# Moving the group-norm group sums to the end of each step, in a two-layer attention kernel

## The chip, the cores and the metric

The kernel runs on one core of one Trainium2 chip. A core has TensorE for matrix products (PE in the profile; its weight loads are shown apart, as PEld), VectorE (DVE), ScalarE (ACT), GpSimd (POOL), and SyncE (SP), which here only issues DMAs. The engines run their own instruction queues in order and wait for each other by semaphores. The metric is the device time of one execution in microseconds; the kernel before takes 1363.04 us, the median of three runs (1362.74 to 1365.95).

## What is computed

The input is 32 images of 16 x 16 tokens with 256 channels. Two residual attention layers follow each other; only the first (shifted windows of 8 x 8 tokens, cosine attention with 16 heads) is touched by the change.

```python
x = x + _L0_conv_ref(_gn(x), L0_conv_Wq, L0_conv_Wk, L0_conv_Wv, ...)
x = x + _L1_conv_ref(_gn(x), L1_conv_Wq_lb, ...)

def _gn(v, G=32, eps=1e-05):          # over the pixels and the 8 channels of a group, per image
    m = jnp.mean(g, axis=(1, 2, 4), keepdims=True)
    s = jnp.var(g, axis=(1, 2, 4), keepdims=True)
    return ((g - m) / jnp.sqrt(s + eps)).reshape(v.shape)

# layer 0, inside each window
qn = q / jnp.maximum(jnp.linalg.norm(q, axis=-1, keepdims=True), 1e-12)
kn = k / jnp.maximum(jnp.linalg.norm(k, axis=-1, keepdims=True), 1e-12)
logits = jnp.einsum('bhnd,bhmd->bhnm', qn, kn) * scale
logits = logits + 16.0 * jax.nn.sigmoid(bias)         # masked for shifted windows, then softmax
```

So each image needs one pair of group statistics before it can be normalized and projected, and one norm per token and head before its queries and keys can be scaled.

## The kernel before

Layer 0 is a software pipeline over the images. In step s, each engine does a fixed list of stages, and each stage has a lag: a stage with lag 3 works on image s + 3. So one step holds the scores of image s, the bounds (row maxima for the softmax) of image s + 1, the transposes of q and k of image s + 2, the projection of image s + 3, and the group statistics of image s + 4. The order inside a step is written out by hand as the list that each engine hands to `pipeline`. Steps 4 to 25 are a hardware loop of 11 iterations with two steps each, an even one at the loop's head and an odd one; the steps before and behind are unrolled.

The stages that matter here:

- `groups` (TensorE, line 458): one tiny fp32 product, 8 columns wide, that sums the channel statistics over the groups of 8 channels. It writes columns 512 to 519 of the PSUM tile `psG`, and signals `g_ready`.
- `variances` (VectorE, lines 636, 639, 642): three tiny instructions, each waiting for the one before. The first reads those columns of `psG` and signals the first count of `gn_chain`; the last puts the variances into two columns of `rs`.
- `norms` (VectorE, line 630, twice a step): the squared norms of q and k, from the squares that ScalarE makes (`square`, line 506) of what `project` (line 443) left in `psA`, into the other 64 columns of `rs`.
- `outputs` (VectorE, line 613): scales the attention output of the step by the softmax sums that `spread_sums` (TensorE, line 465) spread out.
- `seeds` and `roots` (VectorE, lines 652 to 688): the inverse square roots of all 66 columns of `rs` at once, by two iterations of 9 instructions in a dependent chain. It signals `newton`, 9 counts an image. Line 688 is the last one.
- `unit_qk` (VectorE, line 703) uses these roots, `turn` (TensorE, line 407) transposes its result.
- `turn_c` (TensorE, line 450) transposes the bounds into `psG`, `copy_c` (ScalarE, line 552) copies them to `ct`, and `scores` (TensorE, line 339, the first stage of the next step) needs `ct`.
- `scores` and `bounds` overwrite all of `psG`, the columns of `groups` too. So `scores` has three waits: `c_out` (for `ct`), `exp_done`, and the first count of `gn_chain` of the last image whose `groups` ran.
- `exponent` (ScalarE, line 522, two halves), then `add_bias` (GpSimd, line 753, two halves), then `sums` (TensorE, line 417). The first half of `add_bias` waits for `newton` as well.

Here and below, the seam of a step is the place between the last stage of one step (`turn_c`) and the first of the next (`scores`).

## Time and profile before

| what | value |
|---|---|
| median of three runs | 1363.04 us |
| the profiled execution: its time | 1363.04 us |
| its span, first to last instruction | 1361.1 us |
| mean granted TensorE clock | 0.971 |
| TensorE busy | 1267.9 us, 93% |
| VectorE busy | 747.6 us, 55% |
| ScalarE busy | 644.4 us, 47% |
| GpSimd busy | 348.2 us, 26% |

Layer 0 takes about the first 590 us, layer 1 the rest. The steady steps of layer 0 last 15.5 to 15.6 us. In the timeline each line begins with the start and the duration in us; the bracket at its end is how long the engine had idled and what released it. The output of an instruction stands left of the arrow, its inputs right of it.

### The profile page before, as it was taken

Reading aid. Unit: us, or ns where it says so; the run is one execution under the profiler, and the core shown is the slowest. Engines: PE = TensorE matmul, PEld = TensorE weight load, DVE = VectorE, ACT = ScalarE, POOL = GpSimd, SP = SyncE. Lnnn points to the kernel's source line nnn. Section 1 sums busy time; section 2 is a strip of 40 time slices with the busy share of each in tenths; the row PEclk is TensorE's granted clock in tenths of the full one; section 3 lists DMA queues with packets and bytes.
Section 4 is the critical chain, followed back from the end, with each engine's and each line's share of the span. In section 5 each row is a group of like instructions: output and inputs, shape, how many; then the busy total and the mean of one; then the engine's idle time right before and its main releaser. Section 6 shows DMA issues by size and latency. Waiting matters only on the chain.

```text
span 1361.1 us, 51638 instructions
## 1 busy us (share of the span) xinstructions
PE 1267.9 (93%) x21788; PEld 918.4 (67%) x21788; DVE 747.6 (55%) x1559; ACT 644.4 (47%) x1115; POOL 348.2 (26%) x336
## 2 busy tenths in 40 slices
PE   6699999999999999759999999999999999999996
PEld 2467667777777777636677777777777777777754
DVE  2567677666777666333545555555555455555531
ACT  2355555556655556303444444444444444444442
POOL 0033333334433334511111111111211111111110
PEclk9699999999999999978999999999999999999998
DMA  2000000000000000010111111111111112111213
GB/s 75 13 19 19 19 23 15 17 18 15 15 19 20 18 4 4 3 34 1 13 37 37 37 35 35 35 35 40 30 42 27 42 27 42 27 42 27 42 29 70
DMA packets 161781, 37.50 MB, mean 28 GB/s; under 512 B 136068, under 2 KB 160918, under 8 KB 161686
## 3 DMA queue, kind: packets, MB, share of 16 engines
q1 hardware_dynamic: 160632, 35.96, 12.1%
q8 instruction: 79, 1.29, 0.4%
q10 hardware_dynamic: 1056, 0.13, 0.1%
q14 instruction: 14, 0.11, 0.0%
HBM read 19.17 MB, written 16.78 MB: 26 GB/s over the span
## 4 chain that ended last, share of the span: by engine, by line
PE 54%; ACT 1%; DVE 0%; DMA 0%; issue 0%
PE psG L972 11%; PE psA L1045 9%; PE psA L1029 7%; PE psG L999 7%; PE psG L1008 6%; PE psA L1057 4%; PE psE L1101 4%; PE psG L984 3%; PE psA L1083 2%; PE psE L1069 1%; PE psE L1093 1%; ACT probs L1127 1%; DVE cm L1178 0%; DMA scratch_heads<-on 0%; DMA rows<-scratch_heads 0%
## 5 line engine op out<-in xcount | busy, mean ns | idle before, releaser
L1178 DVE TENSOR_REDUCE cm<-psG 128x4 f32<-128x1024 f32 (+1 forms) x256 | 245.1, 958 | 317.5 <-PE psG L1008 317.5
L1127 ACT ACTIVATE probs<-psG 128x1024 f32<-128x1024 f32 (+1 forms) x256 | 207.7, 811 | 231.9 <-PE psG L984 231.9
L1230 POOL TENSOR_SCALAR_AFFINE_SELECT probs<-probs 128x1024 f32<-128x1024 f32 x128 | 139.7, 1091 | 611.0 <-ACT probs L1127 611.0
L753 POOL TENSOR_TENSOR probs<-probs,ebias 128x1024 f32<-128x1024 f32 x64 | 149.6, 2359 | 368.3 <-DVE shift L688 256.9
L999 PE MATMUL psG<-stack 32*128 32x256 f32 (+1 forms) x2048 | 237.9, 349 | 5.3 <-DVE cm L1178 4.1
L972 PE MATMUL psG<-stack 32*128 32x512 f32 (+1 forms) x1024 | 235.3, 535 | 7.9 <-ACT probs L1127 7.8
L999 PEld LDWEIGHTS psG<-stack 32*128 32x128 f32 x2048 | 156.0, 185 | 13.1 <-DVE cm L1178 5.2
L443 PE MATMUL psA<-probs,xh 128*128 128x512 f32 x256 | 131.4, 640 | 9.3 <-ACT xh L562 5.3
L1045 PE MATMUL psA<-xh,wqk 128*128 128x256 f32 x512 | 126.4, 392 | 5.8 <-DVE xh L1209 5.8
L696 DVE TENSOR_REDUCE cm<-psG 128x16 f32<-128x1024 f32 x64 | 75.4, 1219 | 100.3 <-PE psG L370 100.3
L972 PEld LDWEIGHTS psG<-stack 32*128 32x128 f32 x1024 | 77.1, 183 | 74.3 <-issue 58.1
L1045 PEld LDWEIGHTS psA<-xh,wqk 128*128 128x128 f32 x512 | 95.5, 197 | 18.4 <-DVE xh L1209 6.5
L1029 PE MATMUL psA<-probs,va 128*32 128x256 f32 (+1 forms) x2048 | 99.8, 337 | 0.0
L522 ACT ACTIVATE probs<-psG 128x1024 f32<-128x1024 f32 x64 | 62.0, 1021 | 70.8 <-PE psG L346 70.8
L984 PE MATMUL psG<-ct,pick 32*128 32x256 bf16 (+1 forms) x1024 | 85.2, 242 | 0.0
L1029 PEld LDWEIGHTS psA<-probs,va 128*32 128x32 f32 x2048 | 58.9, 112 | 37.3 <-issue 16.2
L506 ACT ACTIVATE probs<-psA 128x512 f32<-128x512 f32 x64 | 38.2, 597 | 88.0 <-PE psA L443 88.0
L443 PEld LDWEIGHTS psA<-probs,xh 128*128 128x128 f32 x256 | 45.7, 199 | 45.7 <-issue 33.3
L339 PE MATMUL psG<-stack 32*64 32x64 f32 x4096 | 52.1, 232 | 21.4 <-ACT ct L552 18.2
L382 PE MATMUL psA<-wv,xh 128*64 128x128 f32 x1024 | 67.1, 283 | 4.8 <-issue 4.8
L984 PEld LDWEIGHTS psG<-ct,pick 32*128 32x128 bf16 x1024 | 51.2, 93 | 30.1 <-issue 28.3
L1142 ACT ACTIVATE ots<-psA 128x512 f32<-128x512 f32 x64 | 38.2, 597 | 63.5 <-PE psA L1029 63.5
(137 smaller groups left out, 2017.2 us busy)
## 6 DMA issues: line engine op xcount, KB each, us to landing
X<-in_xr SPq DMA_DIRECT2D x32, 256.0 KB, 2.7
scratch_heads<-on SPq DMA_DIRECT2D x64, 128.0 KB, 3.0
rows<-scratch_heads SPq DMA_DIRECT2D x32, 256.0 KB, 3.1
out<-X SPq DMA_DIRECT2D x32, 256.0 KB, 2.2
probs<-in_wqk SPq DMA_DIRECT2D x1, 512.0 KB, 4.2
wv<-in_wv SPq DMA_DIRECT2D x2, 256.0 KB, 4.4
wqk<-in_wqk SPq DMA_DIRECT2D x1, 512.0 KB, 3.9
probs<-in_wo SPq DMA_DIRECT2D x1, 256.0 KB
```

Source lines behind the costliest of these rows:

```text
L443: last = nc.tensor.matmul(A[t][:], xh[i.k][:, c, t * P:(t + 1) * P], wqk[:, c, :], start=(c == 0), stop=(c == CT - 1))
L696: nc.vector.reduce_max(cm[:, t, :].rearrange("p (r s) -> p r s", s=COL)[:, :, 0:SLOTS], banks.rearrange("p r (s k) -> p r s k", k=WTOK), A ...
L753: nc.gpsimd.tensor_tensor(both, both, bias.unsqueeze(2).to_broadcast([P, 4, WINDOWS, WTOK]), ALU.mult).then_inc(biased, 1)
L972: nc.tensor.matmul(G[:, bank * 512:bank * 512 + 2 * b.size].rearrange("p (e q) -> p e q", e=2), kt[i.k][own_rows(r), o, b.keys_of * P:(b.k ...
L984: last = nc.tensor.matmul(G[:, at:at + b.size], pick[own_rows(r), e, :], ct[o][own_rows(r), b.queries], start=False, stop=True, skip_group ...
L999: nc.tensor.matmul(G[:, at:at + b.size], qm[i.k][own_rows(r), o, e, b.queries_of * P:(b.queries_of + 1) * P], kt[i.k][own_rows(r), o, b.ke ...
L1008: last = nc.tensor.matmul(scores[:, :, b.bound_diagonal:b.bound_diagonal + P], identb[:, :], (below if o else above)[:, :].unsqueeze(1).to ...
L1029: last = nc.tensor.matmul(A[0 if o else 2][COL * c:COL * (c + 1), to:to + b.size], va[i.k][:, b.keys_of, TILE_HEADS * o + 2 * r + e, :], w ...
L1045: last = nc.tensor.matmul(A[o][:, n * TOKENS:(n + 1) * TOKENS], wqk[:, c, n * CH + o * P:n * CH + (o + 1) * P], xh[i.k][:, c, :], start=(c ...
L1127: nc.scalar.activation(weights[:, at:at + 4 * b.size].rearrange("p (r x) -> p r x", r=2), banks, ACT.Exp).then_inc(exp_done, 1)
L1178: nc.vector.reduce_max(cm[o][:, b.queries_of, :].rearrange("p (r x) -> p r x", x=COL)[:, first:first + 2, 0:2], banks.rearrange("p r (e k) ...
L1230: nc.gpsimd.affine_select(out=diagonal, in_=diagonal, compare_op=ALU.is_ge, fill=0.0, base=0, pattern=[[0, 8], [sign, P]], channel_multipl ...
```

## The change

In the queue of TensorE, `groups` moves from between the two halves of `project` to the end of the step, behind `turn_c`. In the queue of VectorE, `variances` moves from ahead of `norms` to behind `outputs`, directly ahead of `seeds`. In the queue of GpSimd, the first half of `add_bias` no longer waits for `newton`. No instruction that computes is added or removed.

```diff
@@ -465,8 +465,8 @@
             pipeline(pe, images, [(scores, 0), (project_v, 1), (output, -1), (bounds, 1), (turn, 2), (sums, 0), (weigh, 0),
-                                  (lambda i: project(i, 0), 3), (groups, 4), (lambda i: project(i, 1), 3), (spread_sums, 0),
-                                  (turn_c, 1)], LAGS, once=(TABLE_STEP, prepare))
+                                  (lambda i: project(i, 0), 3), (lambda i: project(i, 1), 3), (spread_sums, 0), (turn_c, 1),
+                                  (groups, 4)], LAGS, once=(TABLE_STEP, prepare))
@@ -728,7 +728,7 @@
                                    (invert_sums, 0), (spread_blocks, 0), (stats_next, -1), (stats_first, 5),
-                                   (variances, 4), (lambda i: norms(i, 0), 3), (lambda i: norms(i, 1), 3), (outputs, 0),
+                                   (lambda i: norms(i, 0), 3), (lambda i: norms(i, 1), 3), (outputs, 0), (variances, 4),
                                    (seeds, 4, 1), (roots, 4, 1)], LAGS,
@@ -745,8 +745,6 @@
                 wait(pool, exp_done, i.count(2, part + 1))
-                if part == 0 and i.plus(3).among(images + 1):
-                    wait(pool, newton, i.plus(3).count(NEWTON))
```

TensorE before, from `groups` of step 3 over the head of the hardware loop to the scores of step 4 (L89 rows are waits or register arithmetic for them, L122 is the loop; L443 is `project`, L465 `spread_sums`, L450 `turn_c`):

```order
L458 MATMUL psG<-bn,gavg 128x8 [waits max_done,stats]
L443 MATMUL psA<-probs,xh 128x512 [waits qk_out]
L443 MATMUL psA<-probs,xh 128x512
L465 MATMUL psE<-probs 128x512 [waits rdx_done]
L450 MATMUL psG<-ident,cm 128x128 [waits max_done]
L450 MATMUL psG<-ident,cm 128x128
L122 UNCONDITIONAL_BRANCH
L122 ISA
L89 REGISTER_ALU [waits c_out]
L89 ISA [waits exp_done]
L339 MATMUL psG<-stack 64x64 [waits gn_chain]
```

The same place on TensorE now:

```order
L465 MATMUL psE<-probs 128x512 [waits rdx_done]
L450 MATMUL psG<-ident,cm 128x128 [waits max_done]
L450 MATMUL psG<-ident,cm 128x128
L458 MATMUL psG<-bn,gavg 128x8 [waits max_done,stats]
L122 UNCONDITIONAL_BRANCH
L122 ISA
L89 REGISTER_ALU [waits c_out]
L89 ISA [waits exp_done]
L339 MATMUL psG<-stack 64x64 [waits gn_chain]
```

`groups` now stands directly ahead of the instruction that waits for VectorE to have read its result; that wait is the last of the three, on the first scores matmul itself.

VectorE before, from the statistics of a step to the start of the root chain (L726 is the last of the statistics, L630 `norms`, L613 `outputs`, L652 the first of `seeds`):

```order
L726 SCALAR_TENSOR_TENSOR bn<-bn,mm 128x4
L636 TENSOR_REDUCE gs<-psG 128x4
L639 SCALAR_TENSOR_TENSOR gm<-gs 128x2
L642 SCALAR_TENSOR_TENSOR rs<-gs,gm 128x2
L630 TENSOR_REDUCE rs<-probs 128x32 x2
L613 TENSOR_TENSOR ot<-psE,ot 128x512
L652 SCALAR_TENSOR_TENSOR rs<-rs 128x66
```

And now:

```order
L726 SCALAR_TENSOR_TENSOR bn<-bn,mm 128x4
L630 TENSOR_REDUCE rs<-probs 128x32 x2
L613 TENSOR_TENSOR ot<-psE,ot 128x512
L636 TENSOR_REDUCE gs<-psG 128x4
L639 SCALAR_TENSOR_TENSOR gm<-gs 128x2
L642 SCALAR_TENSOR_TENSOR rs<-gs,gm 128x2
L652 SCALAR_TENSOR_TENSOR rs<-rs 128x66
```

The three instructions of `variances` went past two `norms` and `outputs`, and stand on the chain that leads into `seeds`.

## Rows read from the trace of the kernel before

**Rows 1.** The busiest engine's line on the page: busy us (share of span) xinstructions

```profile
PE 1267.9 (93%) x21788; PEld 918.4 (67%) x21788; DVE 747.6 (55%) x1559; ACT 644.4 (47%) x1115; POOL 348.2 (26%) x336
```

**Rows 2.** Windows of two steps: us, busy (x) of PE, PEld, DVE, ACT, POOL, PEclk, DMA share, GB/s

```profile
219.20:234.80 15.60, 14.92 (x422) 11.34 (x422) 11.27 (x31) 9.24 (x17) 6.35 (x6) 1.00 0.06 17
...
234.80:250.30 15.50, 14.93 (x424) 11.36 (x424) 11.14 (x31) 9.18 (x17) 6.33 (x6) 1.00 0.06 17
```

**Rows 3.** Waits from 35 to 510 us: total us, times, longest us

```profile
POOL probs L753 <- DVE shift L688: 228.3, 17, 76.7
...
PE psG L339 <- ACT ct L552: 16.3, 28, 0.7
...
PEld psE L417 <- POOL probs L753: 5.6, 21, 2.1
...
PE psG L339 <- issue: 2.8, 2, 1.4
```

**Rows 4.** Timeline, weight loads around `groups`: start us, us, engine, line, idle before

```profile
230.56 0.19 PEld L458 LDWEIGHTS psG<-bn,gavg 128*128 128x128 f32 x1 [0.24 <-issue]
...
231.64 0.19 PEld L443 LDWEIGHTS psA<-probs,xh 128*128 128x128 f32 x1 [0.24 <-issue]
```

**Rows 5.** Timeline, the seam ahead of an even step

```profile
233.13 0.60 ACT L506 ACTIVATE probs<-psA 128x512 f32<-128x512 f32 x1 [1.34 <-PE psA L443]
...
233.76 0.69 DVE L630 TENSOR_REDUCE rs<-probs 128x32 f32<-128x512 f32 x1 [0.94 <-ACT probs L506]
...
234.21 0.38 ACT L552 ACTIVATE ct<-psG 128x256 bf16<-128x256 f32 x1 [0.48 <-PE psG L450]
234.36 0.68 DVE L613 TENSOR_TENSOR ot<-psE,ot 128x512 f32<-128x512 f32 x1
...
234.82 0.89 PE L339 MATMUL psG<-stack 32*64 32x64 f32 x65 [0.65 <-ACT ct L552]
234.96 0.22 DVE L652 SCALAR_TENSOR_TENSOR rs<-rs 128x66 f32<-128x66 f32 x1
```

**Rows 6.** Timeline, seam and first 7 us of an odd step

```profile
219.25 1.53 PE L339 MATMUL psG<-stack 32*64 32x64 f32 x124 [0.55 <-ACT ct L552]
...
219.49 0.22 DVE L652 SCALAR_TENSOR_TENSOR rs<-rs 128x66 f32<-128x66 f32 x1
...
221.15 1.94 ACT L522 ACTIVATE probs<-psG 128x1024 f32<-128x1024 f32 x2 [2.02 <-PE psG L346]
...
222.16 0.15 DVE L688 SCALAR_TENSOR_TENSOR shift<-gs,rs_y 128x2 f32<-128x2 f32 x1
222.34 1.29 DVE L703 TENSOR_TENSOR probs<-psA,rs_y 128x512 f32<-128x512 f32 x2
222.39 4.68 POOL L753 TENSOR_TENSOR probs<-probs,ebias 128x1024 f32<-128x1024 f32 x2 [9.09 <-DVE shift L688]
...
226.22 0.86 PEld L407 LDWEIGHTS psA<-ident,probs 128*128 128x128 f32 x8 [0.20 <-issue]
```

**Rows 7.** Timeline, the seam of an unrolled step (scores of image 28)

```profile
523.50 1.53 PE L339 MATMUL psG<-stack 32*64 32x64 f32 x124 [0.47 <-ACT ct L552]
523.89 0.22 DVE L652 SCALAR_TENSOR_TENSOR rs<-rs 128x66 f32<-128x66 f32 x1
```

**Rows 8.** Timeline, VectorE's first variances and seeds

```profile
23.86 0.17 DVE L636 TENSOR_REDUCE gs<-psG 128x4 f32<-128x8 f32 x1 [9.60 <-PE psG L458]
...
24.45 0.23 DVE L652 SCALAR_TENSOR_TENSOR rs<-rs 128x66 f32<-128x66 f32 x1
```

**Rows 9.** Timeline, TensorE released by VectorE

```profile
66.34 1.29 DVE L703 TENSOR_TENSOR probs<-psA,rs_y 128x512 f32<-128x512 f32 x2
...
67.69 1.54 PE L407 MATMUL psA<-ident,probs 128*128 128x128 f32 x6 [2.40 <-DVE probs L703]
```

**Rows 10.** Timeline, GpSimd released by ScalarE with no `newton` pending (image 31)

```profile
567.44 1.94 ACT L522 ACTIVATE probs<-psG 128x1024 f32<-128x1024 f32 x2 [1.95 <-PE psG L346]
568.54 2.35 POOL L753 TENSOR_TENSOR probs<-probs,ebias 128x1024 f32<-128x1024 f32 x1 [6.24 <-ACT probs L522]
```

## The prediction

> **What bounds the kernel now.** I read the page first, then windows of single steps, the waits of layer 0, and last the timeline around the seam of a step and around the root chain. The page has TensorE busy for 93% of the span [rows 1]. Two neighbouring steps last 15.6 and 15.5 us, and in each TensorE is busy for 14.92 us at full granted clock, while VectorE has 11.3 and GpSimd 6.3 [rows 2]. So layer 0 goes at TensorE's pace, and what I want is every place where TensorE idles in a step. The waits name one that repeats: the scores matmuls wait for ScalarE's `ct`, 28 times, 16.3 us [rows 3]. The wait of `sums` for GpSimd is 5.6 us over 21 times, one of them 2.1 us; the other 20 come to 0.17 us each, no more than the 0.20 us by which the loads of `turn` follow on work that nothing holds up [rows 6]. GpSimd's large idle time behind line 688 (228.3 us) is the idle time of an engine that has spare time. The few long "issue" gaps (2.8 us in two of them) are TensorE waiting for instructions, wherever they fall.
>
> At the seam TensorE has to idle anyway: `turn_c`, then ScalarE's copy (234.21, 0.38 us), then scores at 234.82, an idle time of 0.65 us ahead of an even step [rows 5], 0.55 us ahead of an odd one [rows 6], and 0.47 us in the unrolled steps [rows 7].
>
> **What `groups` gives back.** Around `groups` the weight loads set the pace: its first load is at 230.56 and the third load of the second `project` at 231.64, 1.08 us later [rows 4]. Loads of `project` alone are 0.43 us apart (0.19 busy, 0.24 idle on the same rows), and with `groups` gone these two places would be two such distances apart, 0.86 us. So everything behind `groups` in the step comes 0.22 us earlier. At the seam, `groups` itself costs TensorE nothing, since it falls into the idle time for `ct`.
>
> **What the new wait takes.** Scores must also wait until VectorE has read what `groups` wrote. Before, that read was made long before the seam. Now it stands behind `norms` and `outputs`. Their chain hangs on TensorE: the second `project` ends, ScalarE squares it (233.13, 0.60 us), the second `norms` starts at 233.76, `outputs` at 234.36, 0.60 us later, and the first of `seeds` at 234.96, again 0.60 us later [rows 5]. All of that comes 0.22 us earlier now, and the first of `variances` takes the place that `seeds` had. It lasts 0.17 us [rows 8]. From VectorE's end to TensorE's start I take 0.06 us, the difference between 67.63 (66.34 plus 1.29) and 67.69 in a case where TensorE waited for VectorE [rows 9]. Since 0.17 plus 0.06 less 0.22 is 0.01, the scores start about where `seeds` started before. The delay of a step is thus read directly as the distance from scores to `seeds` in the trace:
>
> - ahead of an even loop step: 234.96 less 234.82, 0.14 us, 11 times: 1.5 us [rows 5];
> - ahead of an odd loop step: 219.49 less 219.25, 0.24 us, 11 times: 2.6 us [rows 6];
> - ahead of the unrolled steps 0 to 3 and 26 to 28: 523.89 less 523.50, 0.39 us, 7 times: 2.7 us [rows 7].
>
> Steps 29 to 31 have no `groups` ahead. The sum is 6.8 us. Nothing in a step absorbs it, as the rest of the step is TensorE work back to back.
>
> How sure the terms are: if TensorE reacted at once and the read started 0.06 us sooner, 29 seams would each be 0.12 us shorter, and the sum 3.3 us. If the release inside the loop took what the `ct` release takes there ahead of an even step (234.59 to 234.82, 0.23 us, against the 0.06 above), 22 seams would be 0.17 us longer, 10.5 us in all. I stay at the low release: the instruction order has the `gn_chain` wait on the matmul itself, behind the register work and the other two waits, so these are over by then.
>
> **What the later `variances` costs further on.** From the first of `variances` to the first of `seeds` it is 0.59 us (23.86 to 24.45) [rows 8], so `seeds` starts 0.37 us behind the start of scores (scores start 0.22 us behind the read), against 0.24 us in an odd step before, and the root chain ends 0.13 us later relative to the scores. `unit_qk` behind it runs from 222.34 to 223.63, and `turn`, which needs it, starts at 226.22 [rows 6]: 2.6 us of cover, so this costs nothing. In the prologue the pipeline is not yet full and the root chain is on the path once, ahead of the first bounds: 0.59 us for `variances` less what `groups` gives back there, 0.3 us.
>
> **What the removed wait gives.** In an odd step the first exponent starts at 221.15, 1.90 us into the step, and the last root instruction at 222.16; `add_bias` starts at 222.39, 3.14 us in [rows 6]. Where no `newton` was pending, `add_bias` came 1.10 us behind the start of the exponent (567.44, 568.54) [rows 10]. So it will start at 3.00 us in, 0.14 us earlier. In the loop that gives TensorE nothing, since `sums` wasn't held up there [rows 3]. In the first step it was: the most that can come back is its 2.1 us, the least the 0.14 us of a usual step, and as the exponent itself bounds most of that wait I take 0.5 us. In the six other unrolled steps `sums` starts right behind GpSimd's end, and I give back 0.5 us for all together, from a possible 0.14 us each.
>
> **The sum.** 6.8 plus 0.3 less 0.5 less 0.5 is 6.1 us, on the profiled execution's 1363.04 us, which is the median as well: 1369.1 us, 0.45% slower. From both ends of the unknown release, and 0.5 us either way for the other terms, the forecast's own range is 1365.1 to 1373.3 us. Two or three long instruction gaps of up to 1.4 us more or less [rows 3] can move it too.
>
> **Rivals.**
>
> *The new wait is over when `ct` is (faster).* If VectorE's read were done before `ct`, scores would start 0.22 us earlier in each of 29 steps, and with the 1.0 us of GpSimd's relief the time would be 1363.0 less 6.4 less 1.0, 1355.6 us. For it speaks only that the read itself needs 0.17 us. Against it, that VectorE starts `outputs` at 234.36 and `ct` is done at 234.59 [rows 5]: the read would have to pass `outputs`, and the queue is in order. Chance 6%.
>
> *The wait costs about what `groups` gives (no change that can be told).* With a net 0.1 us a seam or less it is 1363 to 1367 us. This needs both a fast reaction of TensorE and an `outputs` that lets the next instruction in sooner than it let `seeds`. Chance 18%.
>
> *GpSimd and VectorE get into each other's way (much slower).* The removed wait kept `add_bias` from ever running beside the root chain. Now `add_bias` comes at 3.00 us into the step, and the last root instruction starts at 0.37 plus 2.67 (219.49 to 222.16 [rows 6]), 3.04 us. If that instruction had to stand back behind both halves of `add_bias` (4.68 us), it would end near 7.9 us, `unit_qk` 1.4 us later at 9.3, and `turn`, due at 6.97 us, would come 2.3 us late, in up to 28 steps: 64 us, 1433 us. In half of the steps it is 1401 us. If it stood back for one half alone (2.35 us), it would end at 5.5 and `unit_qk` at 6.9 us, just in time, and the loss is near nothing; so it decides from the second half on. Against it speaks that the two start at the same moment and that the root instruction lasts only 0.15 us. Chance 6%.
>
> The Trainium skill, "SBUF — State Buffer", in its section on the two sides of SBUF, has a rule for just this: a VectorE instruction with two SBUF inputs and a GpSimd instruction that reads SBUF share a port pair, whichever starts first holds it for its whole length, and the other is blocked. The root instructions have two SBUF inputs. No row here has the two engines side by side in this way, since the removed wait excluded it.
>
> *The forecast*, slower by 4.1 to 11 us: chance 70%.
>
> **Chances and range.** About 0.3%, 4.1 us, is what can be told from no change. Faster by more than that: the first rival, 6%. Within it: the second, and a small part of the forecast's spread, 20%. Slower: 74%, the rest of the forecast with the third rival. The range that holds 8 in 10 takes in the forecast's own and most of the second rival: 1364.3 to 1374.5 us.
>
> **What the changed profile would show.** Right: the two `project` stages back to back; behind `turn_c` the two matmuls of `groups`; scores released by line 636 of VectorE instead of by `ct`, with an idle time near 0.9 us; `outputs` followed by line 636 after 0.60 us; steps of 15.7 us both even and odd; `turn` and `bounds` without a new wait; `add_bias` released by the exponent in every step. Wrong: scores still released by `ct`; root instructions of 2 us or more, or a gap ahead of line 688 or 703; a wait of `turn` for line 703. If layer 1, from 590 us on, changed its length, the cause would be one that I don't have.

## The result, and the profile after

The changed kernel takes 1419.7 us (1410.5 to 1425.1) against 1364.5 us of the kernel before, a ratio of 1.038 [1.032, 1.044]. A second measurement gave 1422.0 against 1365.0, 1.042 [1.033, 1.051]. Forecast were 1369.1 us and a range up to 1374.5. So the sign was right and the size wrong by a factor of nine: 55 us instead of 6. The profiled execution of the first measurement fell into a slower state of the chip, so the rows below are of the second one (its own time is 1425.5 us, its span 1423.8 us, 62.7 us above that of before).

From the page of the changed kernel, the busy line that answers to [rows 1]:

```profile
PE 1281.5 (90%) x21788; PEld 934.6 (66%) x21788; DVE 827.6 (58%) x1559; ACT 649.1 (46%) x1115; POOL 348.5 (24%) x336
```

TensorE has as many instructions as before and 13.6 us more busy time (1267.9 before). VectorE has 80.0 us more (747.6 before) with the same 1559 instructions. An engine that does no more work and is busy for 80 us longer is being held up inside its instructions. First the two last root instructions, from the changed kernel's view by line (durations in ns, least, median and most):

```profile
L686 DVE TENSOR_TENSOR rs_y<-rs_y,scale x33: 191/2286/2397, 27.0 to 608.4; 128x32 f32<-128x32 f32 x33
...
L688 DVE SCALAR_TENSOR_TENSOR shift<-gs,rs_y x33: 148/2329/2364, 27.1 to 608.5; 128x2 f32<-128x2 f32 x33
```

Instructions of 0.19 and 0.15 us last 2.3 us in 18 and 17 of their 33 executions, and what they last beyond their usual time is 76.0 of the 80.0 us. The timeline of one odd loop step (start us, us, engine, line, idle before) shows what that does:

```profile
350.77 0.15 DVE L636 TENSOR_REDUCE gs<-psG 128x4 f32<-128x8 f32 x1
...
350.98 1.53 PE L339 MATMUL psG<-stack 32*64 32x64 f32 x124 [0.88 <-DVE gs L636]
...
351.52 0.23 DVE L652 SCALAR_TENSOR_TENSOR rs<-rs 128x66 f32<-128x66 f32 x1 [0.21 <-DVE rs L642]
...
352.88 1.94 ACT L522 ACTIVATE probs<-psG 128x1024 f32<-128x1024 f32 x2 [2.48 <-PE psG L346]
...
353.98 4.67 POOL L751 TENSOR_TENSOR probs<-probs,ebias 128x1024 f32<-128x1024 f32 x2 [13.15 <-ACT probs L522]
354.09 2.29 DVE L686 TENSOR_TENSOR rs_y<-rs_y,scale 128x32 f32<-128x32 f32 x1
...
356.31 2.35 DVE L688 SCALAR_TENSOR_TENSOR shift<-gs,rs_y 128x2 f32<-128x2 f32 x1
...
358.70 1.29 DVE L703 TENSOR_TENSOR probs<-psA,rs_y 128x512 f32<-128x512 f32 x2
...
360.04 1.09 PE L407 MATMUL psA<-ident,probs 128*128 128x128 f32 x8 [2.02 <-DVE probs L703]
...
361.06 1.10 PE L417 MATMUL psE<-probs 128*32 128x64 f32 x64
```

The seam is what was forecast: scores released by line 636, 0.88 us idle. But `add_bias` starts 3.00 us into the step and line 686 at 3.11 us, 0.11 us too late. It ends with the first half of `add_bias`, and line 688 lasts until the end of the second. `unit_qk` (line 703) ends at 359.99, and `turn` starts 9.06 us into the step instead of the 6.97 us before the change [rows 6]. In an even step the margin is much smaller, and the same happens:

```profile
371.85 4.66 POOL L751 TENSOR_TENSOR probs<-probs,ebias 128x1024 f32<-128x1024 f32 x2 [11.56 <-ACT probs L522]
371.86 2.39 DVE L686 TENSOR_TENSOR rs_y<-rs_y,scale 128x32 f32<-128x32 f32 x1
```

This is the outcome of the third rival, to which the prediction gave 6%, but not quite its sequence: the rival had the last root instruction stand back behind both halves, and here two instructions stand back, one behind each half. Both signs that the prediction named for it are there: root instructions of 2 us or more, and a wait of `turn` for line 703.

The waits from 35 to 540 us (total us, times, longest us) have the new releaser in the place of `ct`, and many more waits of `turn` for line 703:

```profile
PE psA L407 <- DVE probs L703: 35.9, 17, 5.6
...
PE psG L339 <- DVE gs L636: 22.1, 24, 1.3
```

In the kernel before, the same stretch has this wait of `turn` only in the prologue (2.4 and 5.6 us; both waits are in the changed kernel's 17 too, as 2.8 and 5.6 us):

```profile
PE psA L407 <- DVE probs L703: 8.0, 2, 5.6
```

One step shows what happens when only one instruction is caught:

```profile
425.68 1.53 PE L339 MATMUL psG<-stack 32*64 32x64 f32 x124 [0.88 <-DVE gs L636]
...
428.80 2.29 DVE L686 TENSOR_TENSOR rs_y<-rs_y,scale 128x32 f32<-128x32 f32 x1
431.00 0.15 DVE L688 SCALAR_TENSOR_TENSOR shift<-gs,rs_y 128x2 f32<-128x2 f32 x1
431.19 1.29 DVE L703 TENSOR_TENSOR probs<-psA,rs_y 128x512 f32<-128x512 f32 x2
...
432.65 1.09 PE L407 MATMUL psA<-ident,probs 128*128 128x128 f32 x8
```

Here line 688 gets through between the halves, and `turn` starts 6.97 us into the step, on time. It takes a second hold-up to cost time, as the rival said.

The windows of three steps of the changed kernel (columns as in [rows 2], which they answer, but one step each):

```profile
351.00:368.80 17.80, 14.90 (x427) 11.39 (x427) 15.62 (x31) 9.48 (x17) 6.31 (x6) 1.00 0.05 15
368.80:388.30 19.50, 16.46 (x422) 12.92 (x422) 15.63 (x30) 9.42 (x17) 6.30 (x6) 0.91 0.05 13
...
425.70:441.40 15.70, 14.82 (x425) 11.38 (x426) 13.39 (x31) 9.25 (x17) 6.37 (x6) 1.00 0.07 20
```

A step that escapes lasts 15.70 us, as forecast. A step that is caught lasts 17.79 us, 2.09 more. About every second of these lasts 19.55 us, with 1.6 us more of TensorE busy time for the same work. In smaller windows and the timeline of that step:

```profile
375.00:378.00 3.00, 0.81 (x56) 0.54 (x45) 2.86 (x4) 1.67 (x5) 3.00 (x5) 1.00 0.00 0
378.00:382.00 4.00, 4.00 (x120) 3.83 (x124) 3.07 (x4) 2.07 (x4) 0.15 (x1) 0.63 0.00 0
```

```profile
379.02 1.93 PE L417 MATMUL psE<-probs 128*32 128x64 f32 x64
...
380.73 1.89 PE L431 MATMUL psA<-probs,vw 128*32 128x64 f32 x64
```

Behind the 2.19 us of idle time ahead of `turn`, the granted clock goes toward its lower level (1.2 GHz, half of the 2.4 GHz), and `sums` and `weigh` take 1.93 and 1.89 us instead of 1.10 and 1.08.

**Where the 62.7 us are.** Taking the starts of scores of images 0 and 31 in both timelines, layer 0's pipeline takes 488.9 us before and 551.7 us after, 62.8 more. What lies ahead (3.1 us more) and behind (3.3 us less) cancels; neither can be told from no change, as two executions of the changed kernel alone have image 0 start at 74.1 and 79.8 us. By steps of the two timelines:

- 13 steps in which `turn` waits in full: 13 times 2.09 is 27.2 us. In 7 of them the clock falls: 7 times 1.77 (19.55 to 19.56 less 17.79) is 12.4 us. Other small differences in these: 1.1 us.
- The seam: 15.70 against 15.52 us in 22 loop steps, 4.0 us, and 1.5 us in the unrolled steps other than the two of the next line.
- The step into the hardware loop and the step out of it: 20.12 and 20.67 us, against 15.89 and 15.82 before. 9.1 us, which no term of the prediction has.
- Loop iterations in which TensorE's instructions are fetched again: 3 (110.97 us for their six steps, 16.8 above clean ones, with a `turn` that is late by 0.39 to 0.97 us in each) against 2 before (71.15 us, 9.1 above): 7.7 us. That instructions are fetched is seen on the DMA queue that carries them (q8): in the step of image 12 of the kernel before, which has such a gap, it moves the four blocks of the line below, in the clean step of image 14 none. TensorE stands in these steps for 1.3 to 2.3 us, released by nothing that the profile shows ("issue").

```profile
q8 instruction: 4, 0.07, 1.4%
```

The sum is 63.0 us, within 0.2 of the whole.

### The profile page after: what moved, and what is told of

It reads as the page before. It is cut to its first block, busy times and chain, and to the rows that moved or that the text cites. A ratio compares the mean times of both kernels' runs of the same rounds, so it can differ in the third digit from the quotient of the medians.

```text
span 1427.8 us, 51609 instructions
## 1 busy us (share of the span) xinstructions
PE 1282.2 (90%) x21788; PEld 933.9 (65%) x21788; DVE 831.6 (58%) x1559; ACT 648.6 (45%) x1115; POOL 348.1 (24%) x336
## 3 DMA queue, kind: packets, MB, share of 16 engines
q8 instruction: 88, 1.44, 0.4%
HBM read 19.17 MB, written 16.78 MB: 25 GB/s over the span
## 4 chain that ended last, share of the span: by engine, by line
PE 52%; ACT 1%; DVE 0%; DMA 0%; issue 0%
PE psG L970 10%; PE psA L1043 8%; PE psA L1027 7%; PE psG L997 7%; PE psG L1006 6%; PE psE L1099 4%; PE psA L1055 4%; PE psG L982 3%; PE psA L1081 2%; PE psE L1067 1%; PE psE L1091 1%; ACT probs L1125 1%; DVE cm L1176 0%; DMA scratch_heads<-on 0%; DMA rows<-scratch_heads 0%
## 5 line engine op out<-in xcount | busy, mean ns | idle before, releaser
L443 PE MATMUL psA<-probs,xh 128*128 128x512 f32 x256 | 121.6, 619 | 9.6 <-ACT xh L562 5.3
L443 PEld LDWEIGHTS psA<-probs,xh 128*128 128x128 f32 x256 | 47.4, 195 | 61.2 <-issue 49.0
L630 DVE TENSOR_REDUCE rs<-probs 128x32 f32<-128x512 f32 x64 | 43.9, 686 | 66.2 <-ACT probs L506 65.9
L339 PEld LDWEIGHTS psG<-stack 32*64 32x64 f32 x4096 | 48.1, 132 | 44.1 <-DVE gs L636 19.4
```

Source lines behind the costliest of these rows:

```text
L339: nc.tensor.matmul(G[e * WTOK:(e + 1) * WTOK, at:at + WTOK], km[i.k][own_rows(r), o, w, e, :], qt[i.k][own_rows(r), o, win(w)], start=(o = ...
L443: last = nc.tensor.matmul(A[t][:], xh[i.k][:, c, t * P:(t + 1) * P], wqk[:, c, :], start=(c == 0), stop=(c == CT - 1))
```

## The experiments

In all, a "clean" step is one with no instruction gap on TensorE and nothing held up.

**1. The wait put back.** The changed kernel with GpSimd's wait again:

```diff
+                if part == 0 and i.plus(3).among(images + 1):
+                    wait(pool, newton, i.plus(3).count(NEWTON))
```

> The changed kernel with the wait of add_bias for newton put back, so only the moves of groups and variances remain. Theory (the loss is GpSimd and VectorE holding each other up once the wait is gone): no root instruction over 0.24 us, scores still released by line 636, steps of 15.7 to 16.0 us. The seams cost 6.8 us, and as the root chain ends about 0.3 us later relative to the scores, add_bias and so sums come some 0.2 us late in 28 steps, 6 us more: 1373 to 1378 us. Rival (the late variances alone put the root chain on the path): near 1420 us, as the changed kernel.

Measured: 1380.1 us, 1.015 [1.009, 1.021]. The timeline at the root chain's end:

```profile
345.93 0.19 DVE L686 TENSOR_TENSOR rs_y<-rs_y,scale 128x32 f32<-128x32 f32 x1
346.04 0.15 DVE L688 SCALAR_TENSOR_TENSOR shift<-gs,rs_y 128x2 f32<-128x2 f32 x1
346.27 2.36 POOL L753 TENSOR_TENSOR probs<-probs,ebias 128x1024 f32<-128x1024 f32 x1 [9.53 <-DVE shift L688]
```

GpSimd starts behind line 688, nothing is held up in any of 33 executions, and about 60% of the loss is gone (3.8% becomes 1.5%). The removal of the wait, together with the move, is the cause of that part. Clean steps are 15.88 us, 0.17 longer than without the wait, as `add_bias` now starts 3.44 us into the step and `sums` after it. The time is 2 us above the expected range. What is left, 1.5% or some 20 us, is more than the seam explains. Experiments 7 to 11 are about that.

**2. The wait gone alone.** The kernel before without GpSimd's wait, and nothing moved:

```diff
-                if part == 0 and i.plus(3).among(images + 1):
-                    wait(pool, newton, i.plus(3).count(NEWTON))
```

> The kernel before with only the wait for newton removed; groups and variances stay where they were. Theory (it is decided by which of the two starts first): in an odd step add_bias would start 3.00 us behind the scores and the last two root instructions at 2.80 and 2.91 us, in an even one at 3.08 and at 2.69 and 2.80 us, so the root chain is through, nothing is held up, and the time is 1361 to 1366 us. In unrolled steps it is 2.94 and 3.05 us against 3.00 and one instruction may be held up, hidden. Rival (removing the wait is by itself enough to lose): over 1390 us.

Measured: 0.999 [0.996, 1.002], no change. In the loop, line 688 starts 0.09 us or more ahead of `add_bias` and lasts 0.15 us, also in the odd steps, where `add_bias` starts 0.06 us before its end: the instruction that starts first isn't held up. In seven of the eight unrolled steps with a root chain line 688 comes second, as the timeline of the last of them shows:

```profile
538.15 0.19 DVE L686 TENSOR_TENSOR rs_y<-rs_y,scale 128x32 f32<-128x32 f32 x1
538.22 2.35 POOL L751 TENSOR_TENSOR probs<-probs,ebias 128x1024 f32<-128x1024 f32 x1 [9.84 <-ACT probs L522]
538.26 2.33 DVE L688 SCALAR_TENSOR_TENSOR shift<-gs,rs_y 128x2 f32<-128x2 f32 x1
```

0.04 us behind GpSimd is enough for a hold-up of 2.2 us, and one half alone costs no time. So the removed wait by itself costs nothing, and the moved `variances` with the wait kept (experiments 1 and 7) cost 1.5%: the removed wait makes the collision possible, and the moved `variances` puts the chain behind `add_bias`.

**3. One input instead of two.** The changed kernel with lines 686 and 688 as reductions of one operand (the scale and the shift are left out of the result):

```diff
-                nc.vector.tensor_tensor(q_part, q_part, scale[:, :].unsqueeze(1).to_broadcast([P, TT, HEADS]),
-                                        ALU.mult).then_inc(newton, 1)
-                nc.vector.scalar_tensor_tensor(out=shift[:, :], in0=gs[:, :, 0], scalar=-1.0, in1=rs_y[:, 64:66],
-                                               op0=ALU.mult, op1=ALU.mult).then_inc(newton, 1)
+                nc.vector.reduce_sum(q_part, q_part.unsqueeze(3), AX_X).then_inc(newton, 1)
+                nc.vector.reduce_sum(shift[:, :], gs[:, :, 0:1], AX_X).then_inc(newton, 1)
```

> The changed kernel with the last two root instructions (lines 686 and 688, two SBUF inputs each) replaced by sums over an axis of length one, which read one tensor of the same size; the logit scale and the mean's part of the shift are left out of the computation. Theory (only an instruction with two SBUF inputs is held up by add_bias): both stay below 0.3 us although add_bias starts beside them, turn waits for nothing, and the time is that of the seams alone, 1367 to 1373 us. Rival (any VectorE access to SBUF is held up, or VectorE as a whole stands still while GpSimd works): 2.3 us each, and 1410 us or more.

The timeline of a loop step of this kernel:

```profile
303.06 4.67 POOL L749 TENSOR_TENSOR probs<-probs,ebias 128x1024 f32<-128x1024 f32 x2 [10.14 <-ACT probs L522]
303.16 0.19 DVE L686 TENSOR_REDUCE rs_y<-rs_y 128x32 f32<-128x32 f32 x1
303.27 0.15 DVE L687 TENSOR_REDUCE shift<-gs 128x2 f32<-128x2 f32 x1
```

They start 0.10 and 0.21 us behind GpSimd's start and aren't held up in any of 33 executions (188 and 146 ns at most). Two operands are a condition of the hold-up. The edit also turns products into reductions, but line 703, a product with one operand in SBUF and one in PSUM, runs beside GpSimd in 56 of its 64 executions in the kernel before and never lasts over 0.69 us. Clean steps are 15.70 us. Yet the time was 1.032 [1.026, 1.038], against the expected recovery: entry and exit of the loop are long here too, and 5 iterations fetch instructions again instead of 3, so that the even step of every second iteration lasts 19.2 to 20.1 us, and the steps beside it 16.4 to 17.3. By time alone this kernel would have spoken against the theory. The durations of the two lines settle it for the hold-up; the expectation for the time, 1367 to 1373 us, was missed.

**4. The same with the wait back,** so the edits of experiments 1 and 3 together.

> The changed kernel with the wait for newton put back and lines 686 and 688 replaced by one-input sums (logit scale and the mean's part of the shift left out). It tells what made the one-input kernel slower than the seams explain: there, loop iterations in which TensorE fetched its instructions again came four times against once with the wait put back. Theory (the fetches follow the timing or the code of these kernels and not the hold-up): I can't say which way; with the same seams and waits as the kernel with the wait put back it should take 1.010 to 1.020 of the time of before. Rival (the replaced instructions themselves cost time): 1.03 as without the wait.

Measured: 1.025 [1.017, 1.033], clean steps 15.86 us, again 5 iterations with refetched instructions. So the loss of experiment 3 is not one of GpSimd and VectorE: with and without the wait these kernels have it.

**5. GpSimd only writes.** The changed kernel where `add_bias` fills its tile with ones and reads nothing (the bias is left out of the result):

```diff
-                wait(pool, exp_done, i.count(2, part + 1))
+                wait_alone(pool, exp_done, i.count(2, part + 1))
...
-                nc.gpsimd.tensor_tensor(both, both, bias.unsqueeze(2).to_broadcast([P, 4, WINDOWS, WTOK]),
-                                        ALU.mult).then_inc(biased, 1)
+                nc.gpsimd.memset(weights[i.k][:, part * 1024:(part + 1) * 1024], 1.0).then_inc(biased, 1)
```

> The changed kernel with each half of add_bias replaced by one fill of the same tile, so that GpSimd only writes SBUF there; the bias is left out and the weights become one. Theory (the hold-up is on the read side): lines 686 and 688 stay at 0.19 and 0.15 us although the fill starts at their time. Rival (any GpSimd access holds them up): they last until the fill ends. The time says little, as a fill is shorter than the product.

The timeline of a loop step:

```profile
317.96 0.19 DVE L686 TENSOR_TENSOR rs_y<-rs_y,scale 128x32 f32<-128x32 f32 x1
317.99 1.86 POOL L751 MEMSET probs<- 128x1024 f32 x2 [10.30 <-ACT probs L522]
318.06 0.15 DVE L688 SCALAR_TENSOR_TENSOR shift<-gs,rs_y 128x2 f32<-128x2 f32 x1
```

Line 688 has two operands and starts while the fill runs, and is not held up (155 ns at most). GpSimd's reading is the other condition. The time of this single execution, 1399.7 us, tells little, for the same reason as in experiment 3.

The Trainium skill, "SBUF — State Buffer", in the section on the two sides of SBUF, says of a VectorE instruction with two SBUF inputs that it competes for a port pair only with a GpSimd instruction that reads SBUF, and that whichever starts first holds the pair for its whole length. The durations of experiments 3, 5 and 2 agree with the three points in turn, with one limit: within 0.02 us the recorded starts don't tell who comes first. In the changed kernel line 686 is held from 0.01 us behind GpSimd's recorded start on (even steps), while in unrolled steps line 688 starts 0.02 us behind it and gets through.

**6. Probes in the kernel before.** A VectorE product of two 2-element operands that nobody needs, put between the halves of `unit_qk`, in the shadow of `add_bias`: once, twice in a row, and twice with the second waiting for the first.

The one and the two in a row (with `range(2 if t == 0 else 0)`), and then the chained ones:

```diff
+                    for n in range(1 if t == 0 else 0):
+                        nc.vector.tensor_tensor(junk[:, 2 * n:2 * n + 2], own[:, :], half_of[:, :], ALU.mult)
```

```diff
+                    if t == 0:
+                        nc.vector.tensor_tensor(junk[:, 0:2], own[:, :], half_of[:, :], ALU.mult).then_inc(probed, 1)
+                        wait(dve, probed, i.count(1))
+                        nc.vector.tensor_tensor(junk[:, 2:4], junk[:, 0:2], half_of[:, :], ALU.mult)
```

> The kernel before, wait for newton kept, with one probe put between the two instructions of unit_qk: a VectorE product of two SBUF inputs of 2 elements each, which nobody uses. It is issued about 3.8 us behind the scores, while add_bias has been running since 3.14 us. Theory (an instruction with two SBUF inputs stands back until the running half of add_bias ends): it shows about 1.7 us, the second unit_qk starts near 5.6 us and ends near 6.3, turn (6.97 us) isn't late, and the time is the same within 0.5%. Rival (no hold-up, or a fixed price of the root chain's place): 0.15 us for the probe, same time.

> As before with two such probes one behind the other. Theory (one probe stands back behind each half): the first shows about 1.7 us, the second 2.35 us, the second unit_qk starts near 7.9 us and ends at 8.6, turn is late by 1.6 us or more in each of some 30 steps: 50 us or more, with TensorE's granted clock lower in some steps behind the idle time. 1400 to 1440 us if the kernel before is at 1353. Rival (both stand back behind one half, then go together): same time as with one probe.

> The kernel before, wait for newton kept, with two probes as above, but the second reads the first one's result and waits for its signal, so it is issued some 0.2 us behind the first one's end, when the second half of add_bias has begun. Theory (whoever starts first holds the pair for the whole instruction): the first probe shows 1.8 us, the second 2.1 to 2.35 us; the second unit_qk ends near 8.6 us, turn is late by 1.6 to 1.8 us in nearly each step, sums with it, and the time is 1.03 to 1.05 of the kernel before. Rival (what stands back once isn't made to stand back again by the next half): 0.15 us for the second probe and the same time as before.

One probe lasts 1.81 us (median), until the end of the first half, and costs no time (0.994 [0.990, 0.999]). Two in a row last 1.89 us together and cost none either (0.995 [0.991, 0.998]). My expectation that each is held for a half of its own was wrong: both get through in the gap. With the wait between them it came out otherwise, by the timeline of a loop step:

```profile
318.25 4.67 POOL L759 TENSOR_TENSOR probs<-probs,ebias 128x1024 f32<-128x1024 f32 x2 [10.81 <-ACT probs L524]
...
318.97 1.65 DVE L710 TENSOR_TENSOR junk<-own,half_of 128x2 f32<-128x2 f32 x1
320.65 2.28 DVE L712 TENSOR_TENSOR junk<-junk,half_of 128x2 f32<-128x2 f32 x1
...
322.85 0.68 DVE L705 TENSOR_TENSOR probs<-psA,rs_y 128x512 f32<-128x512 f32 x1
...
323.58 0.44 PE L409 MATMUL psA<-ident,probs 128*128 128x128 f32 x2 [1.48 <-DVE probs L705]
```

The second is held for 2.28 us, `turn` waits 1.48 us, steps last 17.0 us, and the kernel is slower: 1.025 [1.017, 1.034]. This makes a loss of the same kind in the kernel before, with nothing moved.

The two root instructions are like the two probes in a row, not like the chained ones: no wait stands ahead of line 688, and it reads `gs` and the last two columns of `rs_y`, which line 686 doesn't write. Yet line 688 is held behind line 686 in 16 of 18 cases. By the recorded starts, the second probe comes 0.01 to 0.02 us ahead of the second half of `add_bias`, and line 688 0.01 to 0.02 us behind it. That line 686, with 32 columns, takes 0.04 us longer than a probe of 2 would account for the difference, but no run tests it.

**7. Variances late, `groups` where it was,** with the wait kept:

```diff
-                                   (variances, 4), (lambda i: norms(i, 0), 3), (lambda i: norms(i, 1), 3), (outputs, 0),
+                                   (lambda i: norms(i, 0), 3), (lambda i: norms(i, 1), 3), (outputs, 0), (variances, 4),
```

> The kernel before with variances moved behind outputs on VectorE, groups left between the halves of project, and the wait for newton kept. Theory (a seam costs the read's place in VectorE's queue, and groups in the middle of the step 0.22 us of TensorE): scores released by line 636, and clean loop steps of 15.88 plus 0.22, 16.1 us, where the kernel with both moves has 15.88: 1.011 to 1.025 of the time before. Rival (the late groups at the seam are what holds the scores): clean steps stay at 15.5 us.

Measured: 1.015 [1.005, 1.025], clean steps 16.09 and 16.11 us, 0.22 above experiment 1. The 0.22 us of `groups` is measured with it. This kernel keeps TensorE's instructions in the order of before, and still the entry and exit of the loop last 20.59 and 22.43 us. Entry and exit are the steps of images 3 and 26, the one into the hardware loop and the one out of it. The timeline at the entry:

```profile
126.02 1.49 PE L339 MATMUL psG<-stack 32*64 32x64 f32 x117 [1.16 <-DVE gs L636]
...
129.66 0.30 PE L339 MATMUL psG<-stack 32*64 32x64 f32 x6 [2.16 <-issue]
```

After 117 matmuls of scores TensorE stands for 2.16 us for its next instruction. All eight kernels of this study in which `variances` is moved and scores itself waits for VectorE's chain have such a gap of 1.7 to 2.5 us at both places, and none of the seven others has it.

**8. Repeats.** The changed kernel and experiment 1 once more.

> The changed kernel itself, once more on this chip, to have it beside the others: lines 686 and 688 at about 2.3 us each in most loop steps, 1.03 to 1.05 of the time of before. The rival for the rest of its loss (fetches of instructions by TensorE) would show as loop iterations with them in another number than the three seen, if they vary from one execution to the next.

> The changed kernel with the wait put back, a second look. If the loop iterations in which TensorE fetches its instructions again (one, before) are a matter of the execution, their number differs now and the time with it, by 5 to 9 us for each; if they belong to the code, it is one again and 1.015 of the time before.

The changed kernel came out at 1.042 (1.038 in the first measurement), with 3 iterations of refetched instructions in both traces. Experiment 1 gave 1383.7 us in a single execution, with 2 iterations of refetched instructions instead of 1 and the same long entry and exit (20.71 and 20.59 us). The number of such iterations varies from run to run of one program. The long entry and exit were there in both executions of each.

**9. Time between the exponent and `add_bias`.** The changed kernel, without the wait, with a GpSimd fill of 0.42 us ahead of the first half:

```diff
-                wait(pool, exp_done, i.count(2, part + 1))
+                wait_alone(pool, exp_done, i.count(2, part + 1))
+                if part == 0:
+                    nc.gpsimd.memset(junk[:, :], 0.0)
```

> The changed kernel, still without the wait for newton, with a fill of 384 unused columns on GpSimd ahead of the first half of add_bias (a full fill of 1024 took 0.95 us, so this one takes some 0.35 us, and it only writes). It moves the start of add_bias from 3.00 to about 3.4 us behind the scores; lines 686 and 688 are issued at 3.11 and 3.21 us in the loop. Theory (only who starts first decides): both stay at 0.19 and 0.15 us in every step, clean loop steps of 15.7 to 15.9 us, and the time is 1.008 to 1.020 of before, like the kernel with the wait put back. Rival (without the wait the two engines hold each other up in any case, or the fill itself holds VectorE up): 2.3 us each and 1.04.

The two root instructions (L687 and L689 here) last at most 195 and 157 ns, clean steps are 15.85 and 15.93 us, and the time is 1.021 [1.015, 1.027] instead of 1.042, at the upper end of what was expected. No operand was changed against the changed kernel and GpSimd still waits for the exponent alone, so only the start of `add_bias` is later, 3.42 us into an odd step. Its distance to the chain's end is what decides.

**10. A later `ct`.** The kernel before, with ScalarE's copy done once more ahead of the real one:

```diff
+                for _ in range(1):
+                    nc.scalar.activation(spare[:, :], G[:, 0:TOKENS], ACT.Copy, scale=-1.0)
                 nc.scalar.activation(ct[:, :], G[:, 0:TOKENS], ACT.Copy, scale=-1.0).then_inc(c_out, 1)
```

> The kernel before, with ScalarE's copy of ct done once more into a spare tile ahead of the real one (0.38 us), so that scores starts 0.38 us later in every step and nothing else moves: usual steps 15.52 plus 0.38, 15.90 us, TensorE idle 0.85 to 1.04 us ahead of scores, released by ct. In all kernels with the variances moved, the first step of the loop and the one behind it have a gap of 1.9 to 2.45 us on TensorE (issue) after 114 to 117 matmuls of scores, and last 19.9 to 22.4 us; in none of the others. Theory A: the gap comes from how long TensorE stands ahead of scores while its next instructions are to be fetched; then it shows here too, at both places. Theory B: it comes with the order of VectorE's work or with VectorE as releaser; then it doesn't show here and both steps last some 16.3 us.

The timeline at a seam of this kernel:

```profile
206.48 1.53 PE L340 MATMUL psG<-stack 32*64 32x64 f32 x124 [0.97 <-ACT ct L555]
```

A single execution: 1361.7 us, beside 1356.4 of before. Clean steps are 15.74 and 15.85 us, less than the 15.90 expected, as scores come only 0.27 us later. Entry and exit last 16.17 and 16.27 us without a gap, and no iteration has refetched instructions. This doesn't yet rule out theory A, the length of the wait: TensorE idles 0.97 us at most in the loop, but only 0.75 us ahead of the two steps in question, where the changed kernel has 1.04 and 0.97 us. Experiment 11 settles it.

**11. Where TensorE waits.** Experiment 1 with the three waits of scores in another order, and with the wait for VectorE's chain put on ScalarE ahead of its copy of `ct`:

```diff
-                wait(pe, c_out, i.count(1))
-                wait(pe, exp_done, i.plus(-1).count(2))
                 if i.plus(3).among(images):
                     wait(pe, gn_chain, i.plus(3).count(3, 1))
+                wait(pe, exp_done, i.plus(-1).count(2))
+                wait(pe, c_out, i.count(1))
```

```diff
-                if i.plus(3).among(images):
-                    wait(pe, gn_chain, i.plus(3).count(3, 1))
...
+                if i.plus(3).among(images):
+                    wait(act, gn_chain, i.plus(3).count(3, 1))
                 nc.scalar.activation(ct[:, :], G[:, 0:TOKENS], ACT.Copy, scale=-1.0).then_inc(c_out, 1)
```

> The changed kernel with the newton wait back (clean steps 15.88 us, entry step of the loop 20.9 and exit step 21.7 us) and the three waits ahead of scores in another order: VectorE's chain first, then the exponent, then ct. VectorE's chain is still the last to be ready. Theory C: TensorE's gap of 1.9 to 2.45 us at entry and exit belongs to a stop at the third of these waits, with the first two behind it; then it is gone here, entry and exit last some 16.3 us, and the run is 11 us shorter than with the wait back. Theory D: it belongs to VectorE as the last one ready, wherever its wait stands; then entry and exit stay near 20 to 22 us. Since the register work of the later waits now follows the release, a usual step can be up to 0.1 us longer.

> The changed kernel with the newton wait back, where ScalarE waits for VectorE's chain ahead of its copy of ct, and scores waits for ct and the exponent alone, as in the kernel before when the chain is done. VectorE's order is the changed one. ct is then copied behind line 636, and scores starts 0.38 us plus a release later than with the wait on TensorE: usual steps of about 16.3 us. If the gap belongs to TensorE's own wait for VectorE (theory C or D), entry and exit are free of it here and last about 16.7 us; if it comes with VectorE's order or with TensorE's position in the code, both still last 20 to 22 us.

With VectorE's chain first: 1379.3 us in a single execution, beside 1356.6. The gaps are still there (1.66 us at entry, 1.72 at exit; steps of 18.84 and 21.45 us), so the wait's place among the three is not the cause. With the chain on ScalarE, VectorE's order is that of the changed kernel and TensorE idles longer than in the changed kernel (1.44 us ahead of the entry, 1.29 us ahead of the exit), but entry and exit last 16.78 and 17.07 us and have no such gap. That rules out the length of the wait and the order of VectorE's work. At these two places the gap goes with scores itself waiting on VectorE's chain. That isn't the whole condition, though: with VectorE's chain first, the steps of images 29 and 30, in which scores waits for `ct` and nothing of VectorE, have the same gap, and in no other kernel:

```profile
550.84 1.52 PE L339 MATMUL psG<-stack 32*64 32x64 f32 x121 [0.57 <-ACT ct L552]
...
554.26 0.31 PE L339 MATMUL psG<-stack 32*64 32x64 f32 x4 [1.91 <-issue]
```

One thing goes with it in every trace: in the steps of images 3 and 26 the first block on the DMA queue of the instructions moves 0.5 to 1.6 us into the step where there is a gap, and 2.0 to 2.8 us into it where there is none. Why it comes early, the runs don't say. The kernel with the chain on ScalarE took 1403.1 us as a whole: usual steps of 16.1 to 16.7 us and 5 iterations with refetched instructions.

## Why the prediction was right or wrong

- *What bounds the kernel, and the 0.22 us of `groups`*: right. Experiments 1 and 7 differ by 0.22 us in a clean step.
- *The new wait at the seam*: right in its mechanism and close in size. Line 636 releases scores, the idle time is 0.88 us (0.9 forecast), scores starts 0.06 us behind the end of line 636 (350.92 to 350.98; 0.15 us in the unrolled steps), and clean steps are 15.70 us (15.7 forecast). The two terms of the loop, 4.1 us, measured 4.0 us. The unrolled term was 0.39 us a step; the steps of images 1 and 27, which have no instruction gap, measured 0.38.
- *The later `variances` costs nothing further on*: this is the step that failed. The prediction had 2.6 us of cover for a chain that ends 0.13 us later; but two of its instructions are held up for 4.4 us in all, and `turn` waits 2.0 to 2.2 us in 13 steps. The term that was mis-sized is the start of `seeds`. `seeds` was put 0.37 us behind scores, by the 0.59 us from line 636 to line 652 in [rows 8]. In the loop it is 0.75 us (350.77 to 351.52), with 0.21 us idle ahead of line 652, so `seeds` starts 0.54 us behind scores. [rows 8] are of the prologue, in unrolled code, and in the loop of the kernel before this idle time can't be seen, as `norms` and `outputs` stood there. With 0.54 plus 2.57 us (351.52 to 354.09) line 686 starts at 3.11 us. With the 0.37 us of the prediction it would start at 2.94 us, ahead of `add_bias`, and only line 688, at 3.04 us, would be caught, for one half (in an even step, with `add_bias` at 3.08 us, not even that one); experiment 2 shows that this costs nothing. So 0.17 us in the start of `seeds` is what stood between 6 and 55 us. In an unrolled step of the changed kernel, where `seeds` starts 0.34 us behind scores, neither is held up (line 688 starts 0.02 us behind GpSimd and lasts 0.15 us, and GpSimd's half takes 2.41 instead of 2.36 us):

```profile
98.37 0.19 DVE L686 TENSOR_TENSOR rs_y<-rs_y,scale 128x32 f32<-128x32 f32 x1
98.46 2.41 POOL L751 TENSOR_TENSOR probs<-probs,ebias 128x1024 f32<-128x1024 f32 x1 [10.91 <-ACT probs L522]
98.48 0.15 DVE L688 SCALAR_TENSOR_TENSOR shift<-gs,rs_y 128x2 f32<-128x2 f32 x1
```

- *The removed wait: `add_bias` at 3.00 us into the step*: exact for an odd step (353.98 less 350.98), which is the one it was read from; in an even step it is 3.08 us, with line 686 0.01 to 0.02 us behind it. No gain from it, as with experiment 2.
- *The third rival, 6%*: this is what happened, in its price (2.3 us forecast for a caught step, 2.09 measured), in the rule that a second hold-up decides, and in "half of the steps" (13 of 28 in full). Two things were wrong. Its sequence had line 688 alone stand back behind both halves, which no run shows: where it is caught alone, it loses one half (2.33 us, experiment 2). The instruction ahead, line 686, has two SBUF operands as well and wasn't asked about, and it takes both. And its chance was too low. The argument against it was that the two start at the same moment and the root instruction lasts only 0.15 us. But the prediction's own numbers had that instruction 0.04 us behind `add_bias`, and an instruction that comes second is held however short it is. With such a margin and a chain whose start rested on a row of other code, 32 to 64 us, the rival's own figures, could not be left outside the range.
- *No row here has the two engines side by side*: right for VectorE's products of two SBUF tensors. But the trace of the kernel before has a hold-up between the same two engines, in layer 1. Line 1209, an instruction of one SBUF tensor and two scalars for each partition, starts beside a running GpSimd instruction 30 times and lasts 0.89 to 0.95 us each time; the other 34 last at most 0.41 us (durations in ns below). It is an instruction of another form, but it showed that a wait between these engines can be worth keeping:

```profile
761.45 1.09 POOL L1230 TENSOR_SCALAR_AFFINE_SELECT probs<-probs 128x1024 f32<-128x1024 f32 x1 [5.73 <-ACT probs L1127]
761.73 0.95 DVE L1209 TENSOR_SCALAR xh<-X,rs_y,shift 128x256 f32 x1
...
L1209 DVE TENSOR_SCALAR xh<-X,rs_y,shift x64: 399/405/954, 591.4 to 1279.1; 128x256 f32 x48, 128x256 f32<-128x256 f32 x16
```

- *Not in the prediction*: the granted clock that falls behind the late `turn` (12.4 us), and the entry and exit of the loop (9.1 us in the changed kernel; 5.1 and 5.9 us in experiment 1, where they are most of what the seam leaves unexplained).
- *Layer 1 unchanged*: from the scores of image 31 on it is 3.3 us less than the 795.5 of before, within the 791 to 799 us of all traces.
- *Still open*: why some loop iterations have TensorE's instructions fetched again (0 to 5 of 11 in these kernels, each some 3 to 7 us), and why the gaps at entry and exit come with scores' wait on VectorE. Neither touches the verdict on the root chain, which rests on single durations.

## What to carry to other kernels

Before a wait is taken out, ask what it kept apart, and not only what it made wait: here it kept two engines from holding each other up, and what it cost was 0.14 us a step, hidden. A hold-up between the same two engines elsewhere in the trace at hand (line 1209) is a reason to ask. Where two events are forecast within 0.1 us of each other and one order costs 2 us a step, both orders belong in the range, and a margin is built in (experiment 9 does it with 0.4 us of filler). Durations read in unrolled code don't hold to 0.1 us in a hardware loop.

## What the runs showed of the hardware

- A VectorE product of 128x2 with two SBUF operands, 0.15 us alone, lasts 2.33 us when it starts 0.04 us behind a GpSimd product of 2.35 us. A reduction with one operand, or the product beside a GpSimd fill, lasts 0.15 us. Within 0.02 us the recorded starts don't decide it: line 686 is held from 0.01 us behind on, line 688 gets through at 0.02 us in unrolled steps, and GpSimd's half then takes 2.39 to 2.41 instead of 2.36 us.
- Two such VectorE products of 128x2 that stand ready in a row both get through between two GpSimd instructions (1.89 us together). Behind line 686 (128x32), line 688 does so in 2 of 18 cases. If the second is issued only when the first is done, GpSimd's next instruction comes first, and the second waits out that one too (2.28 us).
- Behind 2.0 to 2.2 us of idle time TensorE's granted clock fell in some steps (0.63 in the window from 378 to 382 us) and stayed full in others, about by turns (7 of 13 in the trace shown). Lines 417 and 431 took 1.93 and 1.89 us against 1.10 and 1.08.
- Ahead of line 652 VectorE idled 0.19 to 0.21 us in the loop, 0.09 us in unrolled steps of the same kernel and 0.04 us in the first one of the prologue, the row that the prediction used (0.75, 0.64 and 0.59 us from line 636). Four waits stand there in the program, whose values are computed in registers in the loop; no run takes them apart.
- TensorE's instructions came late by 1.7 to 2.5 us at the entry and exit of the hardware loop with one order of VectorE's work and not with another, and TensorE's own instructions in the same order (experiment 7 against before).
- A VectorE instruction of one SBUF tensor and two scalars for each partition, 0.40 us alone, lasted 0.89 to 0.95 us beside a GpSimd instruction of 1.09 us that started ahead of it (line 1209, 30 of 30 times).
